# Routing a mixture of experts inside the decoder of an LSTM: projection, norm, routing and scatter per 128 steps

## The edit

The decoder is written out for all 1101 steps. Behind each step every engine may carry one piece of the routing of the 128 steps that lie a group back (`follow`); the last group, of 77 steps, is done behind the decoder (`finish`). The pieces take two banks of PSUM, so the gates i, g and o now share a bank, and ScalarE waits for all of them. The norm's root is found on VectorE, the gates by a tanh. Each expert has a region of 35 tiles of slots of its own in the scratch array, so that a row's slot there is known from the rows before it; the array has 2376 tiles (one array) where there were 137 (two arrays), all cleared during the encoder. After the decoder a list of the tiles in use is made, the experts load through it, and the slots are corrected behind them for the packed answers.

```diff
@@ ScanStream
-        if shared:
-            self.z_f, self.z_ig = [bank("z_f")], [bank("z_igo")]
-            self.z_o = self.z_ig
-        else:
-            self.z_f, self.z_ig, self.z_o = ([bank(f"{n}{i}") for i in range(2)] for n in ("z_f", "z_ig", "z_o"))
+        self.z_f, self.z_igo = ([bank(f"{n}{i}") for i in range(banks)] for n in ("z_f", "z_igo"))
...
     def act_rest(self, act, t, k):
-        act.wait_ge(self.ig_ready, t + 1)
+        act.wait_ge(self.o_ready, t + 1)
         act.activation(self.cell_by[:, :, 1:3].rearrange("p b g -> p g b"),
...
-        if not self.shared:
-            act.wait_ge(self.o_ready, t + 1)
         act.activation(self.out_by[:, :, 1], self.z_of(k, 3), ACT.Tanh, scale=1.0 / Z_SCALE)\
...
@@ decoder
+    def follow(eng_step, t):
+        if t >= P:
+            eng_step(t // P - 1, t % P)
+    def finish(eng_step):
+        for d in range(P):
+            eng_step(T_TILES - 1, d)
...
     @block.tensor
-        def seed(group, which=(0, 1, 2)):
-            sets = ((s.z_f, (1,)), (s.z_ig, (0, 2)), (s.z_o, (3,)))
+        def seed(group, which=(0, 1)):
+            sets = ((s.z_f, (1,)), (s.z_igo, (0, 2, 3)))
...
+                for q, g in enumerate(gates):
+                    for i in range(3):
+                        m = z[i][:, g * B:(g + 1) * B]
+                        pe.matmul(out[:, :, q, :], c["ident_bf"][:, :], m[:, None, :].to_broadcast([H, GROUP, B]),
...
+        def route(g, d):
...
+            if 2 <= d < 2 + B:
+                b = d - 2
+                ins = pe.matmul(ps_a[:, b * D:(b + 1) * D], hist[:, b, g * P:(g + 1) * P], w_out[:, :], ...)
...
+            if 20 <= d < 20 + B:
+                ins = pe.transpose(ps_b[0:D, b * P:(b + 1) * P], XN[:, b * T_TILES + g, 0, :], ident[:, :])
...
-        time_loop(pe, step)
+        for t in range(T):
+            s.pe_step(pe, U, t, t)
+            if t % GROUP < 2:
+                seed(t // GROUP + 1, [t % GROUP])
+            follow(route, t)
+        finish(route)
...
     @block.vector
+        def route(g, d):
+            def behind(name):
+                dve.wait_ge(by_dve.sem, by_dve.before(name, g))
...
+            if 16 <= d < 19:
+                q = d - 16
+                behind(f"square{q}")
+                mark(dve.tensor_tensor(part[:, :], rinv[:, :], rinv[:, :], ALU.mult))
+                behind(f"slope{q}")
+                mark(dve.scalar_tensor_tensor(part[:, :], part[:, :], -0.5, var[:, :], ALU.mult, ALU.mult))
+                behind(f"better{q}")
+                mark(dve.scalar_tensor_tensor(rinv[:, :], part[:, :], 1.5, rinv[:, :], ALU.add, ALU.mult))
+            if d == 19:
+                behind("norm")
+                mark(dve.tensor_tensor(normal, cen[:, :, :], wide(rinv), ALU.mult))
...
     @block.gpsimd
+        def scatter(g, m):
+            b, k = divmod(m, 2)
+            n = rows_of(g)
+            i = b * T_TILES + g
+            pool.wait_ge(by_dve.sem, by_dve.after("slot", g))
+            if g or m:
+                pool.wait_ge(scattered, 16 * (2 * B * g + m))
+            pool.indirect_dma_start(c["slots"], bass.IndirectOffsetOnAxis(ap=moe.slot[0:n, k, i:i + 1], axis=0),
+                                    XN[0:n, i, 0, :], None).then_inc(scattered, 16)
+        LATER = 56
+        for at in range(0, T, GROUP):
+            keep(at, min(GROUP, T - at))
+            g, n = at // P - 1, at % P - LATER
+            if g >= 0 and 0 <= n < GROUP * B:
+                for m in range(n // GROUP * 2, n // GROUP * 2 + 2):
+                    scatter(g, m)
+        for m in range(2 * B):
+            scatter(T_TILES - 1, m)
+        pool.wait_ge(scattered, 16 * 2 * B * T_TILES)
...
-SCRATCH_TILES = SLOT_TILES + 1
+EXPERT_ROWS = LEVELS * P
+SCRATCH_TILES = E * LEVELS + SLOT_TILES
...
@@ experts
-        route(nc, a, c, slot, gate, combine, owner)
-        scatter_rows(nc, c, slot, combine)
-        run_experts(nc, c, owner)
-        gather_answers(nc, c, slot, gate)
+        list_tiles(nc, c, table)
+        run_experts(nc, c, table)
+        gather_answers(nc, c)
...
@@ run_experts
             def load(n, h, m):
                 if not early(n):
-                    sp.wait_ge(added, n)
-                for k in range(2):
-                    sp.dma_start(raw[k][:, h, :, :], src[k][:, bass.ds(n, 1), :, :][:, 0, :, :])\
-                      .then_inc(loaded[h], 16)
+                    sp.wait_ge(turned, n - 1)
+                for j in range(BATCH):
+                    e = sp.value_load(tile[:, bass.ds(n * BATCH + j, 1)], min_val=0, max_val=SCRATCH_TILES - 1)
+                    sp.dma_start(rows[:, h, j, 0:D], src[:, bass.ds(e, 1), :][:, 0, :]).then_inc(loaded[h], 16)
...
+            for k in range(2):
+                chain(dve.tensor_tensor(moe.room[:, :, :], moe.hot[:, k, :, :],
+                                        moe.shift[:, None, :].to_broadcast([P, N_TILES, E]), ALU.mult))
+                chain(dve.tensor_reduce(moe.shifts[:, k, :], moe.room[:, :, :], AX.X, ALU.add))
+            chain(dve.tensor_tensor(moe.slot_f[:, :, :], moe.slot_f[:, :, :], moe.shifts[:, :, :], ALU.add))
+            chain(dve.tensor_copy(moe.slot[:, :, :], moe.slot_f[:, :, :]))
...
@@ program
-            layer_norm(nc, c, "_2")
-            experts(nc, a, c)
+            experts(nc, c)
```

More of the change, by code:

```diff
@@ L683, in lstm @@
             decoder(nc, a, c, dec, h_last, hist)
[L684 to L725, removed]
 class RecurrentWeights:
@@ L950, in _, with __init__, before, after @@
             s.dve_full(dve, h_last[:, d, :])
+ROOT_GUESS = float(0x5f3759df)
+class Done:
+    def __init__(self, sem, names):
+        self.sem, self.names = sem, names.split()
+    def before(self, name, g):
+        return g * len(self.names) + self.names.index(name)
+    def after(self, name, g):
+        return self.before(name, g) + 1
 def decoder(nc, a, c, ctx, h_last, hist):
@@ new lines, in decoder @@
+    w_out, b_out = sb("w_out", [H, D]), sb("b_out", [P, D])
+    wr, br = sb("wr", [D, E]), sb("br", [P, E])
+    iota_i, iota_e = sb("iota_i", [P, E], I32), sb("iota_e", [P, E])
+    base_i = sb("base_i", [P, E], I32)
+    before, ones = sb("before", [P, P], BF16), sb("ones_bf", [P, P], BF16)
+    cen, sq = sb("row_cen", [P, B, D]), sb("row_sq", [P, B, D])
+    mean, var, rinv, part = (sb(n, [P, B]) for n in ("row_mean", "row_var", "row_rinv", "row_part"))
+    part_i = sb("row_part_i", [P, B], I32)
@@ new lines, in decoder @@
+    logits = sb("logits", [P, B, E])
+    top, top_i = sb("top", [P, B, 8]), sb("top_i", [P, B, 8], U32)
+    gap, side = sb("gap", [P, B]), sb("gap_side", [P, B])
+    choice = sb("choice", [P, B, 2])
+    both = sb("both", [P, B, E], BF16)
+    place, room, mix = (sb(n, [P, B, E]) for n in ("place", "room", "mix"))
+    mixT = sb("mixT", [E, B, P])
+    ps_a = ctx.enter_context(nc.psum_tensor("follow_a", [P, BANK], F32))
+    ps_b = ctx.enter_context(nc.psum_tensor("follow_b", [P, BANK], F32))
@@ new lines, in decoder @@
+    by_pe = Done(sem("by_pe"), "project turn score total rank mix_turn mix")
+    by_act = Done(sem("by_act"), "square columns0 columns1 tanh mix_columns0 mix_columns1")
+    by_dve = Done(sem("by_dve"), "add sum mean center spread eps shift guess square0 slope0 better0 square1 slope1 better1 square2 slope2 better2 norm logit "
+                  "max0 max1 max2 max3 index0 index1 index2 index3 gap choice hot0 hot1 both "
+                  "carry0 carry1 carry2 carry3 place room0 slot0 room1 slot1 slot gate0 gate1 mix0 mix1 mix mixed")
@@ L1013, in seed @@
                 out = bank[group % 2][:, 0:GROUP * n * B].rearrange("p (t g b) -> p t g b", t=GROUP, b=B)
[L1014 to L1017, removed]
-        seed(0)
[L1021 to L1025, removed]
@@ L1034, in _ @@
         s.act_half(act)
-        def step(t, k, j):
-            s.act_forget(act, t, k)
-            s.act_rest(act, t, k)
+        def route(g, d):
+            if d == 11:
+                act.wait_ge(by_dve.sem, by_dve.after("center", g))
+                act.activation(sq[:, :, :], cen[:, :, :], ACT.Square).then_inc(by_act.sem, 1)
+            if d in (24, 25):
+                half = d - 24
+                act.wait_ge(by_pe.sem, by_pe.after("turn", g))
+                act.activation(XT[0:D, :].rearrange("p (b t) -> p b t", b=B)[:, 2 * half:2 * half + 2, g * P:(g + 1) * P],
+                               ps_b[0:D, 2 * half * P:(2 * half + 2) * P].rearrange("p (b n) -> p b n", b=2),
+                               ACT.Copy).then_inc(by_act.sem, 1)
+            if d == 43:
+                act.wait_ge(by_dve.sem, by_dve.after("gap", g))
+                act.activation(side[:, :], gap[:, :], ACT.Tanh, scale=0.5).then_inc(by_act.sem, 1)
+            if d in (64, 66):
+                half = (d - 64) // 2
+                act.wait_ge(by_pe.sem, by_pe.after("mix_turn", g))
+                act.activation(mixT[:, 2 * half:2 * half + 2, :].rearrange("p b n -> p (b n)"),
```

(265 more changed lines are left out.)

284 lines of the change are left out of this document (115 added, 169 removed).

## What the kernel has to compute

```python
h = _L0_tok_ref(x, ...); h = jnp.concatenate([h, txt], axis=1)
h = h + _L0_attn_ref(_layernorm(h))     # LSTM encoder (both directions), decoder, projection
h = h + _L0_ffn_ref(_layernorm(h))      # 64 experts, the best 2 of each row
h = h + _L1_attn_ref(_layernorm(h))     # graph attention
h = h + _L1_ffn_ref(_layernorm(h))      # mixture of depths

def _L0_attn_ref(x, ...):
    latent = jnp.concatenate([_lstm(x @ Wf + bf, Uf), _lstm(x @ Wb + bb, Ub, reverse=True)], -1)
    rep = jnp.broadcast_to(latent[:, None, :], ...)
    dec = _lstm(rep @ Wd + bd, Ud, return_sequences=True)   # the same input at every step
    return dec @ Wo + bo

def _L0_ffn_ref(x, ...):
    logits = xf @ Wr + br
    topk_logits, topk_idx = jax.lax.top_k(logits, 2)
    gates = jax.nn.softmax(topk_logits, axis=1)
    for e in range(64):
        out = out + combine[:, e:e + 1] * (jax.nn.relu(xf @ W1[e] + b1[e]) @ W2[e] + b2[e])
```

## Where the time went without the edit

| | |
|---|---|
| median of three runs | 4256.66 us |
| the profiled execution, its own time | 4254.55 us |
| its span in the trace | 4252.7 us |
| TensorE matmul busy | 2857.7 us (67%) |
| VectorE busy | 2641.6 us (62%) |
| ScalarE busy | 2106.0 us (50%) |
| GpSimd busy | 310.8 us (7%) |
| first to last state of the decoder (VectorE, line 626) | 1838.7 to 3477.0 us |
| scatter, us from issue to landing | 2.1, x72 |
| HBM written | 16.95 MB |

### Profiler output for the unedited kernel

How to read it: one execution, slowest core, us unless ns; L and a number is a source line. 1 busy time by engine, 2 the same in 40 slices (tenths; PEclk the granted TensorE clock), 3 DMA queues, 4 the chain that set the end, 5 groups by cost and what they waited for, 6 DMA issues and landing times. The chain is left out here.

```text
span 4252.7 us, 183804 instructions
## 1 busy us (share of the span) xinstructions
PE 2857.7 (67%) x66233; PEld 2405.5 (57%) x66235; DVE 2641.6 (62%) x18540; ACT 2106.0 (50%) x16794; POOL 310.8 (7%) x662
## 2 busy tenths in 40 slices
PE   8599999999999999954444444444444443293577
PEld 3488888888888888843333333333333342293322
DVE  4677777777777777755555555555555557021487
ACT  1577777777777777744444444444444430020143
POOL 6000000000000000000000000000000000635100
PEclk9555555555555555555555555555555555555586
DMA  2200000000000000020000000000000000131000
GB/s 75 86 0 0 0 0 0 0 0 0 0 0 0 0 0 0 0 41 0 0 0 0 0 0 0 0 0 0 0 0 0 0 1 2 36 90 37 7 0 12
DMA packets 81574, 41.30 MB, mean 10 GB/s; under 512 B 69552, under 2 KB 75760, under 8 KB 80496
## 3 DMA queue, kind: packets, MB, share of 16 engines
q1 hardware_dynamic: 58961, 31.45, 2.8%
q10 hardware_dynamic: 17952, 4.46, 0.5%
q0 software_dynamic: 4608, 4.73, 0.4%
HBM read 23.66 MB, written 16.95 MB: 10 GB/s over the span
## 5 line engine op out<-in xcount | busy, mean ns | idle before, releaser
L566 PE MATMUL z_f_dec<-out_sub_dec,U 128*128 128x4 f16 x3303 | 267.4, 174 | 909.9 <-DVE out_sub_dec L626 909.9
L566 PEld LDWEIGHTS z_f_dec<-out_sub_dec,U 128*128 128x128 bf16 (+1 forms) x3303 | 176.5, 110 | 1011.5 <-DVE out_sub_dec L626 1011.5
L586 ACT ACTIVATE state_dec<-z_f_dec 128x4 f32<-128x4 f32 x1101 | 174.0, 158 | 702.7 <-PE z_f_dec L566 702.7
L566 PE MATMUL z_igo_bwd<-out_sub_bwd,U 128*128 128x4 f16 x9909 | 516.9, 166 | 2.9 <-issue 2.9
L566 PE MATMUL z_igo_fwd<-out_sub_fwd,U 128*128 128x4 f16 x9909 | 517.7, 166 | 0.0
L608 DVE SCALAR_TENSOR_TENSOR cell_add_dec<-state_dec,c_half_dec 128x4 f32<-128x4 f32 x1101 | 179.4, 163 | 519.9 <-ACT state_dec L586 519.9
L566 PEld LDWEIGHTS z_igo_fwd<-out_sub_fwd,U 128*128 128x128 bf16 (+1 forms) x9909 | 449.9, 105 | 0.0
L566 PEld LDWEIGHTS z_igo_bwd<-out_sub_bwd,U 128*128 128x128 bf16 (+1 forms) x9909 | 445.7, 104 | 2.8 <-issue 2.8
L566 PE MATMUL z_ig_dec<-out_sub_dec,U 128*128 128x4 f16 x6606 | 361.2, 166 | 0.0
L566 PE MATMUL z_igo_bwd<-out_rest_bwd,U 128*128 128x4 f16 x3303 | 330.0, 166 | 2.7 <-issue 2.7
L566 PE MATMUL z_igo_fwd<-out_rest_fwd,U 128*128 128x4 f16 x3303 | 329.9, 166 | 0.0
(11 more groups left out here) (347 smaller groups left out, 10456.4 us busy)
## 6 DMA issues: line engine op xcount, KB each, us to landing
raw<-slots SPq DMA_DIRECT2D x68, 128.0 KB, 2.3
slots<-zeros SPq DMA_DIRECT2D x8, 1024.0 KB, 11.2
answers<-res ACTq DMA_DIRECT2D x34, 128.0 KB, 2.0
gamma<-in_L_tok_d_gamma_batched SPq DMA_DIRECT2D x8, 512.0 KB, 7.9
expert_w<-in_L_ffn_W SPq DMA_DIRECT2D x1, 2048.0 KB
slots<-XN,slot POOLq DMA_INDIRECT x72, 2.1
got<-answers,slot POOLq DMA_INDIRECT x72, 2.4
x_rows<-in_x SPq DMA_DIRECT2D x4, 256.0 KB, 7.2
```

Source lines behind the costliest of these rows:

```text
L566: return pe.matmul(out, U[part][:, g * H:(g + 1) * H], h, start=False, stop=last, skip_group_check=True)
L586: act.activation(self.forget[:, :], self.z_of(k, 1), ACT.Tanh, scale=1.0 / Z_SCALE)\
```

## A guess before measuring

The decoder was taken as a serial recurrence of 1101 steps of about 1.49 us, followed by 226 us of exposed work. 4257 - 163 + 20 and about 5 made 4119 us; the forecast was 4115 us, range 4065 to 4185.

## Timing with the edit

Run time went down by 3.0%.

The kernel with the change takes 4128.03 us, the median of four runs (4125.84 to 4128.62), against 4254.76 us for the kernel before (4251.61 to 4257.84): a ratio of 0.9701, 95% interval 0.9684 to 0.9718. The profiled execution took 4128.33 us, its span 4126.6 us. That is 126.1 us less than the span of before.

| stretch | before | after | difference |
|---|---|---|---|
| start to first decoder state | 1838.7 | 1842.8 | +4.1 |
| first to last decoder state | 1638.3 | 1646.2 | +7.9 |
| last decoder state to first transpose of expert rows | 235.7 | 67.2 | -168.5 |
| first to last transpose of expert rows | 140.9 | 166.5 | +25.6 |
| last transpose to first gather | 14.1 | 18.5 | +4.4 |

The account below looks back on a forecast made before the run.

Parts of the forecast that it names:

- The exposed rest: Behind the decoder: last row group's operations, scatters and slot-tile list stay exposed, some 63 us of 226, a gain of 163 us.
- The 30 and the 18: Behind the decoder: 30 us for some fifty short dependent operations, about 18 us for the slot-tile list with its small transfers.
- Pieces between the steps: Decoder steps: most routing pieces fit the gaps; chained small ones and the twelve seed products overrun at times, about 15 us.
- the late gate tanh: Decoder steps: tanh of two gates starts 0.11 us later, almost level with the forget product; 0 to 0.02 us a step, about 5 us.
- Four smaller loads per batch: Expert stage: four smaller loads per batch instead of two should stay hidden; no cost put in the sum.
- The correction of the slots: Behind the experts: correcting the slots adds 5 us.
- The way to be slower: Decoder: late instructions, late tanh and pieces add 0.15 us a step, 165 us more, about 4280 us; chance of slower 0.05.
- The large term: Behind the decoder: eight ninths of 226 us of projection, norm, routing and scatter go under the recurrence, a gain of 163 us.
- its own sum: Whole kernel: 4257 - 163 + 20, and about 5 for the tie in the scan, makes 4119 us.

## Review

### Why the prediction was right in the sum and wrong in some of its terms

The main cause of the gain is that eight of the nine groups of projection, norm, routing and scatter now run in the gaps of the decoder's steps. From the last decoder state to the first product of the experts it took 235.7 us before and takes 67.2 us now. With all routing moved behind the decoder again, in the new form, it took 263.7 us and the kernel 4326.68 us, more than the 4257.69 us of the kernel before beside it: nothing of the gain comes from a leaner form, nor from writing the decoder out, which that run does too.

- **The exposed rest, predicted at 63 us of 226, a gain of 163 us: right.** It is 67.2 of 235.7 us, a gain of 168.5. The parts were roughly right as well: until the first scatter 19.8 us, where 30 were put down for the operations in all; the eight scatters 21.7 us at 2.94 us each; and from the last scatter to the first expert rows 25.7 us, where 18 were put down for the list. The 30 and the 18 were guesses that no row of the kernel before was given for, and they erred in opposite directions.
- **Pieces between the steps, predicted to cost 15 us, and the late gate tanh, 5 us: both cost nothing.** Steps last 1.4870 us with pieces and 1.4867 us with all pieces taken away. The tanh of two gates starts 0.11 us later and level with the forget product, which the scan waited for in any case. The estimate took pieces that do not fit a gap to push the next step; the gaps held them, but for eight steps that were longer by 0.35 us together.
- **Four smaller loads per batch "should stay hidden": wrong, and the largest miss.** The step that failed is the one that set four smaller loads against two and put their cost at nothing, without a reason. It left out what the queue must now do ahead of each: read a tile number from the table and compute an address. One load takes the queue 1.255 us so, four take 5.02 us, and a batch of four slot tiles had taken 140.9 / 33 = 4.27 us. The stage grew from 140.9 to 166.5 us, 5.05 us a batch. With the number taken from the loop counter in place of the table (so that other rows reach the experts), and four loads a batch still, the stage took 144.6 us and the kernel 4107.19 us.
- **The preparation ahead of the first step was not in the sum at all:** 9.06 us. VectorE waited that long ahead of the first decoder step for loads and for an addition of 5.03 us on GpSimd. With the wait moved 135 steps later the kernel took 4127.66 us, no measurable gain: half of the time came back as one VectorE instruction of 4.73 us, 0.16 in other steps, that stood beside the same addition and ended with it.
- **The correction of the slots, predicted at 5 us: right in size.** From the last transpose to the first gather it took 14.1 us before and takes 18.5, 4.4 more; the correction itself runs from 3729.1 to 3739.9 us, past the last store of answers at 3733.9 and up to the gather at 3741.2. No run took it out.
- **The way to be slower, steps that grow by 0.15 us from written-out instructions that arrive late, the late tanh and the pieces together, did not happen:** the written-out steps last 1.4867 to 1.4883 us in four profiles, the looped ones 1.4880: no difference. (One long step of each profile with the change is left out, the one with the wait or the hold by the addition.)

The large term, 163 us for 168.5, was right by its mechanism. That 4119 us by the sum came as near to 4128 us as it did is in part luck, for two large errors had opposite signs: 20 us predicted for the steps that were not paid, and about 35 us for loads and preparation that were. The forecast of 4115 us lay 4 us under its own sum, without a reason. The first state of the decoder came 4.1 us later than before in the profiled run, and between 2.6 and 7.1 us later in all four profiles of kernels with it, against one profile of before. Of these, 1.6 to 4.8 us (2.4 in the profiled run) were there at the encoder's first step, ahead of the clearing of the slot array, which starts 1.3 us behind that step in the profiled run. The encoder itself took 1.0 to 2.3 us longer (1.6 in the profiled run); the clearing (85.70 MB written in all, against 16.95) is a candidate for that part only, and no run took it out.

### What to carry to other kernels

A serial recurrence with gaps on every engine is room for other work, and work cut into pieces that fit the gaps can be free: here the stretch behind the loop shrank from 263.7 us, with the same work laid bare, to 67.2 us, and the steps did not grow. Behind such a move, price what becomes dynamic: a queue that must read a number and compute an address for each transfer has a rate of its own, which is to be set against the pace of the stage that it feeds. Setup work that a late piece needs should not be waited for ahead of the loop, and where it lies on GpSimd beside VectorE's critical steps, count what it holds up: here 4.43 us.

### What the runs showed of the hardware

- A load whose address comes from a table in SBUF took its queue 1.255 us in this loop, of which the read itself was 0.268 us and the load's issue 0.338 us; with the address from the loop counter the queue had 66.7 us to spare in the stage. The Trainium skill gives about 600 ns as the floor of `tensor_load` (DMA: Bandwidth & Descriptors, section Latency and other measured facts); the record of the instruction here is shorter, 262 to 592 ns, and the whole cycle of a load, 1.255 us, twice as long.
- Indirect scatters with one in flight came 2.94 us apart; in the kernel before, with two in flight, the 72 started within 90.5 us, 1.27 us apart (1.33 if the whole stretch of 96 us is shared out).
- 1101 decoder steps written out ran at 1.4870 us each and looped ones at 1.4880 us, no difference, though the instructions brought in by DMA grew from 0.66 to 4.02 MB.
- A VectorE instruction on 128 x 4 numbers took 4.73 us in place of 0.16 beside a GpSimd addition of 5.03 us, and the two ended within 0.02 us of each other.
